# A four-part GNN and FFN stack: the last layer's routed f32 products become three f16 products of split operands, with the summed and split weights prepared in the first layer

**Profile.** The page is one execution under the profiler, slowest core; times in us unless marked ns, Lnnn a source line. Parts: engine busy times, 40 slices in busy tenths (PEclk is TensorE's granted clock), DMA queues, the critical chain, the costliest instruction groups (busy, mean ns, idle before and its releaser), DMA issues.

```text
span 891.3 us, 22490 instructions
## 1 busy us (share of the span) xinstructions
PE 794.5 (89%) x6665; PEld 652.3 (73%) x6665; DVE 635.8 (71%) x2253; ACT 557.9 (63%) x1232; POOL 506.6 (57%) x697
## 2 busy tenths in 40 slices
PE   2999998999789996887998879499999999999987
PEld 2888886888678884655776655278878887887986
DVE  5658888788888776885778985386777767654663
ACT  0747766777567775655776642356767676766674
POOL 2324787888678777485055777787766632111220
PEclk9979999999999999999999999699999999999999
DMA  9713435051418214687888859667777866534453
GB/s 375 297 49 142 183 129 214 28 220 49 193 44 304 78 40 159 186 269 229 243 242 239 235 156 391 238 203 249 247 270 240 275 230 218 186 96 120 133 176 119
DMA packets 107322, 171.40 MB, mean 192 GB/s; under 512 B 10788, under 2 KB 73828, under 8 KB 105668
## 3 DMA queue, kind: packets, MB, share of 16 engines
q1 hardware_dynamic: 99012, 153.18, 51.2%
q0 software_dynamic: 8192, 16.79, 6.1%
HBM read 134.51 MB, written 29.39 MB: 184 GB/s over the span
## 4 chain that ended last, share of the span: by engine, by line
PE 56%; DVE 14%; POOL 13%; issue 9%; ACT 3%; DMA 2%; SPq 1%; DVEq 1%; ACTq 1%; POOLq 0%
PE ps L1289 11%; PE ps L1187 9%; PE ps L1584 6%; PE ps L795 5%; PE ps L811 4%; POOL expert_rows L537 4%; POOL work L1014 4%; PE ps L1606 3%; PE ps L1302 3%; PE ps L1279 3%; PE ps L1594 3%; PE ps L783 2%; PE ps L1600 2%; POOL work L1502 1%; PE ps L1203 1%
## 5 line engine op out<-in xcount | busy, mean ns | idle before, releaser
L1014 POOL DMA_INDIRECT work<-expert_out,work x128 | 145.3, 1135 | 41.0 <-issue 33.1
L537 POOL DMA_INDIRECT expert_rows<-work x128 | 136.4, 1065 | 43.4 <-issue 28.9
L1584 PE MATMUL ps<-work,adjT 128*128 128x129 f32 x1024 | 133.5, 285 | 9.1 <-DVE work L1387 9.1
L1289 PE MATMUL ps<-tables,espace 128*128 128x128 f32 x1024 | 133.1, 276 | 3.4 <-DVE espace L1235 1.8
L1584 PEld LDWEIGHTS ps<-work,adjT 128*128 128x128 f32 x1024 | 124.3, 198 | 9.1 <-issue 9.1
L1187 PE MATMUL ps<-adjT,work 128*128 128x512 f32 x256 | 124.3, 610 | 4.2 <-DVE work L1055 4.2
L1289 PEld LDWEIGHTS ps<-tables,espace 128*128 128x128 f32 x1024 | 124.3, 192 | 4.3 <-issue 2.2
L1252 POOL TENSOR_SCALAR work<-work 128x1 f32<-128x1 f32 x64 | 18.9, 296 | 136.2 <-DVE work L1239 73.2
L823 ACT ACTIVATE adjT<-ps,eb 128x512 f32<-128x512 f32 x92 | 58.2, 684 | 54.6 <-PE ps L795 50.7
L1270 ACT ACTIVATE tables<-ps,btab 128x128 f32<-128x128 f32 x256 | 79.5, 366 | 20.6 <-issue 10.6
L1235 DVE TENSOR_TENSOR espace<-espace,ws 128x512 f32<-128x512 f32 x128 | 82.0, 681 | 10.3 <-DMA espace<-in_wr 10.3
(11 more groups left out here) (192 smaller groups left out, 1759.0 us busy)
## 6 DMA issues: line engine op xcount, KB each, us to landing
adjT<-in_adjT SPq DMA_DIRECT2D x65, 512.0 KB, 5.6
espace<-in_wr SPq DMA_DIRECT2D x64, 512.0 KB, 4.5
adjT<-in_adjT SPq DMA_DIRECT2D x7, 4096.0 KB, 14.3
adjT<-expert_rows SPq DMA_DIRECT2D x46, 256.0 KB, 3.1
expert_out<-work SPq DMA_DIRECT2D x46, 256.0 KB, 3.5
work<-espace SPq DMA_DIRECT2D x46, 128.0 KB, 3.1
expert_rows<-work SPq DMA_DIRECT2D x18, 256.0 KB, 3.0
espace<-s_out_rows SPq DMA_DIRECT2D x8, 512.0 KB, 6.2
```

Source lines behind the costliest of these rows:

```text
L537: G.indirect_dma_start(xs_rows, bass.IndirectOffsetOnAxis(slot[:, ring, k, i:i + 1], 0), zhl[:, ring, i, :], None).then_inc(r_scat[phase(t ...
L1014: G.indirect_dma_start(yg[:, par, i, k, :], None, y_rows[q], bass.IndirectOffsetOnAxis(places[:, par, i, k:k + 1], 0)).then_inc(c_gath[par ...
L1289: mm = M.matmul(ps[:, D_H[l + 1], c * P:(c + 1) * P], wr[:, t.n % WRR, l, k * HE + c * P:k * HE + (c + 1) * P], hD[l][:, t.s % 2, k * P:(k ...
L1584: mm = M.matmul(ps[:, t.s % 2, 0:D + 1], adjT[:, p, i, m * P:(m + 1) * P], xn[:, p * TB + m, :], start=(m == 0), stop=(m == TB - 1))
```

**Old kernel.**

| what | value |
|---|---|
| measured, median of 3 | 896.05 us (896.04 to 899.28) |
| profiled execution, own time / span | 893.21 / 891.3 us |
| busy PE, DVE, ACT, POOL | 794.5, 635.8, 557.9, 506.6 us |
| granted clock, mean | 0.979 of full speed |

**Task.**

```python
# x: 8 x 1024 x 128, adj: 8 x 1024 x 1024; all f32
x = x + gnn0(layernorm(x), adj)      # agg = eps*x + adj @ x; W1 (128->512), rmsnorm, silu, W2
x = x + moe(layernorm(x))            # 8 experts, top 2, 128->256->128, gelu
x = x + gnn1(layernorm(x), adj)      # normalized Laplacian, W_self, W_neigh, softplus
x = x + ffn1(layernorm(x))           # the last layer, below

def ffn1(x, route_id, Wi, bi, Wr, br, Ws, bs, Wo, bo):   # 64 blocks of 128 tokens
    h = relu(x @ Wi.T + bi)                              # 128 -> 256
    for l in range(2):
        shared = h @ Ws[l, 0].T + bs[l, 0]               # 256 -> 256
        routed = h @ Wr[l, e].T + br[l, e]               # e = route_id of the block, 16 experts
        h = relu(shared + routed + h)
    return h @ Wo.T + bo                                 # 256 -> 128
```

**Modification.** The 16 experts' weights plus the shared weights are computed once each, during stage A: from its step 10 on, one expert per step. GpSimd adds the shared weights to expert e in step 10+e, ScalarE rounds 16 times the sum to f16 in step 11+e, and DVE takes the f16 remainder in step 12+e. SyncE stores both halves in DRAM and then loads expert e+2 into the buffer that came free. Adjacency loads of graphs 2 and 3 stand in this queue behind experts 6 and 14. In stage D the two f16 halves are loaded (as many bytes as the f32 weights before), DVE splits the activations of each of the two layers, and TensorE forms three f16 products for each f32 product. D's lag grows from 7 to 9 steps. In stage C the gathers of later graphs are set one step later, and the softplus sum is put together in another order. Some semaphores are merged, with the same waits.

```diff
-LAG_D = 7
+LAG_D = 9
...
+        WROW = L1 * HB * HE
+        wst = espace[:, 2 * E * HE:3 * E * HE].rearrange("p (k w) -> p k w", k=2)
+        weff = nc.dram_tensor("routed_weights", [P, E1, 2 * WROW], F16, kind="Internal").ap()
...
+        whl = [eb2.rearrange("p e d -> p (e d)").bitcast(F16), tables[:, TABLES - WROW:TABLES].bitcast(F16)]
...
+        W_AT = 10
+
+        def routed(tile, lag):
+
+            t = tile(W_AT + lag)
+            return t.n if t and t.n < E1 else None
+
+        def routed_pool(pool, tile):
+
+            G = nc.gpsimd
+            if (e := routed(tile, 0)) is not None:
+                pool.wait_ge(w_load[e % 2], 16 * (e // 2 + 1) + (16 if e % 2 == 0 else 0))
+                if e == 0:
+                    for l in range(L1):
+                        for c in range(HB):
+                            w = ws[:, l * HB + c, c * P:(c + 1) * P]
+                            G.tensor_tensor(w, w, ident[:], ALU.add).then_inc(w_sum, 1)
+                    pool.wait_ge(w_sum, L1 * HB)
+                G.tensor_tensor(wst[:, e % 2], wst[:, e % 2], ws[:].rearrange("p a h -> p (a h)"), ALU.add).then_inc(w_sum, 1)
+
+        def routed_act(act, tile):
+
+            if (e := routed(tile, 1)) is not None:
+                act.wait_ge(w_sum, L1 * HB + e + 1)
+                if e >= 2:
+                    act.wait_ge(w_store[e % 2], 16 * (e // 2))
+                nc.scalar.activation(whl[e % 2][:, 0:WROW], wst[:, e % 2], ACT.Copy, scale=WSCALE).then_inc(w_hi, 1)
+
+        def routed_dve(dve, tile):
+
+            if (e := routed(tile, 2)) is not None:
+                dve.wait_ge(w_hi, e + 1)
+                nc.vector.scalar_tensor_tensor(whl[e % 2][:, WROW:2 * WROW], wst[:, e % 2], WSCALE, whl[e % 2][:, 0:WROW],
+                                               ALU.mult, ALU.subtract).then_inc(w_lo, 1)
+
+        def routed_load(sp, e):
+
+            sp.dma_start(wst[:, e % 2].rearrange("p (l w) -> p l w", l=L1), in_ap["wr"][:, :, e]).then_inc(w_load[e % 2], 16)
+
+        def routed_store(sp, e):
+
+            sp.wait_ge(w_lo, e + 1)
+            sp.dma_start(weff[:, e], whl[e % 2]).then_inc(w_store[e % 2], 16)
+            if e + 2 < E1:
+                routed_load(sp, e + 2)
...
-        wr = wc([WRR, L1, HB * HE])
+        wr = wc([WRR, 2, L1, HB, HE], F16)
+        h_hl = [w.bitcast(F16).rearrange("p (b a c) -> p b a c", b=2, a=2) for w in (w2[:].rearrange("p c d -> p (c d)"), rmsw[:])]
...
-        LAG_GATHER = 5
+        LAG_GATHER, LATE_GATHER = 5, 4
...
-                    sp.dma_start(wr[:, t.n % WRR], in_ap["wr"][:, :, bass.ds(e, 1)].rearrange("p l a h -> p l (a h)")).then_inc(d_wr[t.n % WRR], 16)
+                    sp.dma_start(wr[:, t.n % WRR].rearrange("p s l a h -> p (s l a h)"), weff[:, bass.ds(e, 1)].rearrange("p e w -> p (e w)")).then_inc(d_wr[t.n % WRR], 16)
...
-            for l in range(L1):
-                for c in range(HB):
-                    k = l * HB + c
-                    V.tensor_tensor(ws[:, k, c * P:(c + 1) * P], ws[:, k, c * P:(c + 1) * P], ident[:], ALU.add)
...
-            if (t := tile(MAIN + 11)) and t.n % HALF == 0:
+            if (t := tile(MAIN + 10)) and t.n % HALF == 0:
                 half = t.n // HALF
-                h = half % 2
-                dve.wait_ge(c_ln, half + 1)
-                V.scalar_tensor_tensor(soft[:, h], ps[:, C_O0 + h], 0.0, soft[:, h], ALU.max, ALU.add).then_inc(c_sp, 1)
+                dve.wait_ge(c_exp, 2 * half + 1)
+                xg = x[:, t.n:t.n + HALF, :].rearrange("p t d -> p (t d)")
+                V.scalar_tensor_tensor(xg, ps[:, C_O0 + half % 2], 0.0, xg, ALU.max, ALU.add).then_inc(c_sp, 1)
             if (t := tile(MAIN + 12)) and t.n % HALF == 0:
                 half = t.n // HALF
+                dve.wait_ge(c_ln, half + 1)
                 dve.wait_ge(c_sp, half + 1)
                 xg = x[:, t.n:t.n + HALF, :].rearrange("p t d -> p (t d)")
                 V.tensor_tensor(xg, xg, soft[:, half % 2], ALU.add).then_inc(c_x, 1)
...
-            if t := tile(7):
+            if t := tile(9):
...
             for l in range(L1):
-                if t := tile(3 + l):
-                    k = t.n % WRR
-                    if l == 0:
-                        dve.wait_ge(d_wr[k], 16 * (t.n // WRR + 1))
-                    w = wr[:, k, l].rearrange("p (c h) -> p c h", c=HB)
-                    V.tensor_tensor(w, w, ws[:, l * HB:(l + 1) * HB], ALU.add).then_inc(d_weff[l], 1)
+                if t := tile(4 + 2 * l):
+                    dve.wait_ge(d_r[l], t.n + 1)
+                    at_least(dve, d_h[l + 1], t.n - 1)
+                    h, hl = hD[l][:, t.s % 2], h_hl[l][:, t.s % 2]
+                    V.tensor_copy(hl[:, 0], h).then_inc(d_split[l], 1)
+                    dve.wait_ge(d_split[l], 2 * t.n + 1)
+                    V.tensor_tensor(hl[:, 1], h, hl[:, 0], ALU.subtract).then_inc(d_split[l], 1)
...
             for l in range(L1 + 1):
-                if t := tile(3 + l):
+                if t := tile(3 + 2 * l):
                     if l:
                         e = act.value_load(route[0:1, t.n:t.n + 1], min_val=0, max_val=E1 - 1)
                     act.wait_ge(d_h[l], t.n + 1)
-                    at_least(act, d_h[l + 1] if l < L1 else d_o, t.n - 1)
+                    at_least(act, *((d_split[l], 2 * (t.n - 1)) if l < L1 else (d_o, t.n - 1)))
                     for c in range(HB):
                         bias = bi[:, c:c + 1] if l == 0 else btab[:, (l - 1) * HB + c, bass.ds(e, 1)]
-                        ins = S.activation(hD[l][:, t.s % 2, c * P:(c + 1) * P], ps[:, D_H[l], c * P:(c + 1) * P], ACT.Relu, bias=bias)
+                        ins = S.activation(hD[l][:, t.s % 2, c * P:(c + 1) * P], ps[:, D_H[l], c * P:(c + 1) * P], ACT.Relu, bias=bias,
+                                           scale=1.0 / WSCALE if l else 1.0)
...
             for l in range(L1):
-                if t := tile(4 + l):
-                    pe.wait_ge(d_weff[l], t.n + 1)
-                    pe.wait_ge(d_r[l], t.n + 1)
+                if t := tile(5 + 2 * l):
+                    if l == 0:
+                        pe.wait_ge(d_wr[t.n % WRR], 16 * (t.n // WRR + 1))
+                    pe.wait_ge(d_split[l], 2 * (t.n + 1))
                     at_least(pe, d_r[l + 1], t.n)
                     for c in range(HB):
                         for k in range(HB):
-                            mm = M.matmul(ps[:, D_H[l + 1], c * P:(c + 1) * P], wr[:, t.n % WRR, l, k * HE + c * P:k * HE + (c + 1) * P],
-                                          hD[l][:, t.s % 2, k * P:(k + 1) * P], start=(k == 0), stop=(k == HB - 1))
+                            for n, (w, a) in enumerate(((0, 0), (0, 1), (1, 0))):
+                                mm = M.matmul(ps[:, D_H[l + 1], c * P:(c + 1) * P], wr[:, t.n % WRR, w, l, k, c * P:(c + 1) * P],
+                                              h_hl[l][:, t.s % 2, a, k * P:(k + 1) * P],
+                                              start=(k == 0 and n == 0), stop=(k == HB - 1 and n == 2))
                     mm.then_inc(d_h[l + 1], 1)
...
-            if t := tile(6):
+            if t := tile(8):
...
+            sp.dma_start(ws[:].rearrange("p a h -> p (a h)"), in_ap["ws"]).then_inc(w_load[0], 16)
+            for e in range(2):
+                routed_load(sp, e)
             load(1, 1, True)
...
-            sp.dma_start(iota_t[0:1], in_ap["c_iotat"]).then_inc(r_iota, 16)
...
+            for e in range(E1):
+                routed_store(sp, e)
+                if e in (6, 14):
+                    load(2 + e // 8, e // 8, False)
+            for k in range(2):
+                sp.wait_ge(w_store[k], 16 * E1 // 2)
+            sp.wait_ge(s_prep_v, PREPARED)
+            for dst, name in CONST2:
+                sp.dma_start(dst, in_ap[name]).then_inc(s_const2, 16)
+            for g in range(4, B):
                 load(g, g % 2, False)
-                if g == 3:
-                    sp.wait_ge(s_prep_v, PREPARED)
-                    for dst, name in CONST2:
-                        sp.dma_start(dst, in_ap[name]).then_inc(s_const2, 16)
             pad_tail(sp, 0)
             for e in range(E):
                 pad_expert(sp, 0, e)
@@ -1400,11 +1464,9 @@
 
...
+                routed_dve(dve, tile)
...
+                routed_pool(pool, tile)
...
+                routed_act(act, tile)
```

More of the change, by code:

```diff
@@ L188, in carve @@
                     a = a.bitcast(dt)
-                names = " ".join("abcd"[:len(shape)])
-                return a.rearrange(f"p ({names}) -> p {names}", **dict(zip("abcd", shape)))
+                names = " ".join("abcde"[:len(shape)])
+                return a.rearrange(f"p ({names}) -> p {names}", **dict(zip("abcde", shape)))
             return carve
@@ L214, in build @@
         s_bias = sem("s_bias")
-        s_w1 = sem("s_w1")
         s_prep_v = sem("s_prep_v")
@@ L280, in build @@
         d_zt = sem("d_zt")
```

(67 more changed lines are left out.)

**Estimate beforehand.** TensorE's work was taken to bound the last stage, and a loop through reload, GpSimd and DVE to slow the first layer. 896 - 30 (last stage) + 38 (first layer) = 904 us, range 872 to 926 us.

**Effect.** The kernel now needs 5.5% more time.

The kernel with the change takes 946.03 us (median of 4, 945.2 to 948.89) where the one before, on the same chip, takes 896.43 us: ratio 1.0552, 95% interval 1.0521 to 1.0583. It is slower, as forecast, but by 50 us instead of 8, and 946 us lies outside the range of 872 to 926 us.

The account below looks back on a forecast made before the run.

Parts of the forecast that it names:

- the side: Whole kernel: slower, chance 0.52, against 0.36 for faster by over 0.5% and 0.12 for within 0.5%.
- TensorE is the limit of the last stages: Last stage: TensorE, never idle (100.00 of 100 us), sets the pace, while DVE has room at 65.90.
- that gain: Last stage: routed products fall from 133.1 to about 97 us, lag returns some 5 us; gains about 30 us.
- the two more steps of lag: End of the last stage: two more steps of lag give back some 5 us of the gain.
- a loop: First layer: load, GpSimd's sum and powers, DVE's split take 15 us per two steps; fourteen steps cost 35 us.
- the sum for the first stage: First layer: 35 us for fourteen steps of the loop, some more for the queue, 38 us in all.
- 3 us for the queue: First layer: 4096 KB adjacency loads, 14.3 us each, ahead of expert loads; some more, making 38 us in all.
- the way to the other side: First layer: loop has slack, only DVE's extra work, about 10 us, is paid; near 876 us; faster 0.36.

**Why the prediction was right about the side and wrong about the size.**

**The main cause.** The kernel became 50 us slower (896.43 to 946.03 us) because the first layer now prepares sixteen experts, one per pipeline step, in a chain that runs through the kernel's one DMA queue, GpSimd, ScalarE and DVE and back to the next load. The first stage ends 68.9 us later, all that follows is 16.1 us shorter. A reload is the load of a later expert into a buffer that came free; a remainder is DVE's f16 remainder, a rounding ScalarE's. Taking pieces away one after the other splits the 68.9 us, each piece as the difference between two kernels in how late the first stage ends:

| piece taken away | late by, us | kernel took, us | piece, us |
|---|---|---|---|
| nothing: the kernel with the change | 68.9 | 946.03 | |
| the reloads: GpSimd's sum waits for a reload that is issued only after DVE's remainder | 42.9 | 920.72 | 26.0 |
| GpSimd's sixteen sums too, and with them what they hold up on DVE | 27.3 | 906.75 | 15.6 |
| ScalarE's waits for late stores too: all stores at the end | 11.8 | 889.4 | 15.5 |
| fourteen of the sixteen experts (their roundings and remainders) | 3.9 | 883.58 | 7.9 |

The last of these kernels prepares two experts in full, and what makes its 3.9 us was not taken apart. The order matters. In the changed kernel itself no wait of ScalarE ends with a store, since GpSimd's sum comes later still: the stores have a price only once the reloads are gone. And with the sums alone taken out, 38.6 us come back (the kernel took 910.35 us), and the reloads then cost only 3.0 us. So the dearest thing is the pair of GpSimd's sum and the reload that it waits for: 41.6 us together, where either one without the other costs 15.6 and 3.0 us. With only two experts prepared the kernel took 883.58 us, ratio 0.9885 (0.9853 to 0.9918) to the kernel before: it is the preparation that turns the gain into a loss.

**Right: TensorE is the limit of the last stages, and shorter products shorten them.** TensorE was busy 241.8 of 242.4 us before and is busy 217.8 of 221.1 us now, in windows of 46.75 and 45.75 tiles: 5.19 us a tile became 4.83.

**Too large: that gain, forecast as 30 us net.** It is 16.1 us from the end of the first stage on. The forecast had the routed products shrink by 36 us and gave back 5 us for the two more steps of lag. It took 63 ns for a split f16 product, from other products of the same shape. The two groups of the last stage in the changed kernel, 654.1 to 875.2 us, give 69 ns (74.9 us for 1080):

```profile
L1345 PE MATMUL ps<-w,espace 128*128 128x128 f16 x552 | 38.3, 219 | 0.0
L1345 PE MATMUL ps<-rmsw,espace 128*128 128x128 f16 x528 | 36.6, 219 | 0.0
```

That is 107 us for 1536 in place of 133.1, so 26 us and not 36. TensorE's busy time agrees: 5.17 us a tile before and 4.76 now, 0.41 us less for each of 64 tiles. Of the remaining 10 us, TensorE's idle time in the window makes 2.7 (3.3 after 0.6 us), and the rest is lost where the last stage begins and ends. From the end of the first stage to the first routed product it is 3.7 us longer than before (256.6 after 252.9). From the last aggregate product to the end 68.9 us pass after 67.4, and this end now holds 19 tiles' worth of routed products instead of 17.5. There TensorE also waits for weights of the routed products, which it never does before this end; its products waited 7.8 us (group of the first of the two layers, 875.2 to 944.1 us):

```profile
L1345 PE MATMUL ps<-w,espace 128*128 128x128 f16 x216 | 15.1, 219 | 7.8 <-DMA espace<-routed_weights 7.8
```

**Right: there is a loop.** The forecast named it: expert e+2 is loaded only after DVE has split expert e, GpSimd's sum waits for it in the same step, and GpSimd's powers (the reciprocal roots for the normalisations) stand behind the sum. The timeline shows each link. With the sum moved behind the powers of its next step the first stage ended 54.4 us late in place of 68.9, and the kernel took 934.65 us, 4.8% above the kernel before where the changed one is 5.5% above.

**Wrong: its size, 38 us forecast for 68.9 measured.** This miss and the gain that came out too small both point to the slower side, so the side of the forecast held. The step that failed is the sum for the first stage: 38 us, from 7.4 us per step in place of 4.8 for fourteen steps (35 us; 7.4 gives 36) and 3 us for the queue. The trace has 9.4 us per step (DVE's L1504, once per tile, 30 to 180 us, sixteen in 150 us; before, eleven in 50 us):

```profile
L1504 DVE SCALAR_TENSOR_TENSOR work<-ps,work,rmsw 128x512 f32<-128x512 f32 x16 | 12.0, 749 | 26.8 <-POOL work L1558 26.8
```

Three things were missing or too small in it, the loop, what the sum holds up and the first reloads. A fourth, the stores, shows its price only in kernels without reloads.

- The loop was counted as two steps long, 15 us. Where it is, the figure is right: three pairs of intervals between reloads took 14.6, 15.7 and 15.2 us. But from 103.9 us on, in every fourth step the router's normalisation on DVE needs a power that GpSimd computes in that same step, behind the sum. There the loop closes in one step: 13.2 us from one reload to the next (94.37 to 107.59), with DVE idle 8.13 us, and 13.8 us the next time (129.12 to 142.91). One more interval of 13.5 us (71.12 to 84.64) holds the router's weight preparation, where DVE waits 5.0 us for TensorE, as it did before the change (5.9 us).
- GpSimd's sum takes 2.35 us of GpSimd (the forecast's 2 was near), but it also stops some operations of DVE until it ends: in the changed kernel eight of them, 15.5 us longer together. The forecast gave it no cost but its length.
- The stores, although in the changed kernel the wait for the sum covers them. ScalarE may not overwrite a buffer before its store has landed. In the kernel without sums and reloads one store landed after 9.8 us, behind the loads of the start, and one after 10.6 us, behind an adjacency load of 4096 KB, instead of 3.2 to 3.7 us; ScalarE waited 14.9 us for the two. Issuing all stores at the end took 15.5 us off (906.75 to 889.4 us). The forecast had the queue delay loads, with 3 us for it.
- The first reloads went out at 38.0 us, behind the first stage's own loads. Expert 2 landed after 9.2 us instead of 4.5, and DVE stood idle 13.2 us, its longest wait in the stage.

**Wrong: the way to the other side.** It said that if the loop had slack, only DVE's extra work would be paid, 10 us, and the time would be 876 us. The price of that work was about right: fourteen roundings and remainders cost 7.9 us, and a kernel that keeps just sixteen of these, with the stores at the end, took 889.4 us, 0.5% less than the one before (ratio 0.9949, 0.9931 to 0.9968). The slack is what the stage did not have.

**What stays open.** With one expert in two steps and nothing left out the kernel took 925.26 us and was still 45.1 us late. With the sum moved to DVE in that kernel, 922.94 us. So the round trip was not all, and moving the work did not help. In the first of the two, GpSimd waited only 13.3 us for reloads, but its sums made fifteen operations of DVE 27.7 us longer; in the second, the sums took 19.5 us of DVE and waited 16.7 us for loads. How the 45 us divide into these and the rest was not tried. TensorE's granted clock was 0.79 of full speed (between its levels of 1.2 and 2.4 GHz) from 30 to 170 us, against 0.95 before, while TensorE was busy 93 instead of 131 us; with the stores at the end it was 0.95 again. The three dearest products of the first stage were busy 13.3 us longer than before (136.7 for 133.5, 76.2 for 68.7, 56.7 for 54.1 us). How much of that delayed the stage was not separated from the waits that came with the lower clock.

**What to carry to other kernels.**

Work "beside" a pipeline is priced by its loops, not by its busy time: follow each buffer from load to the operation that frees it, and see in which step the next load may go out and who stands behind the engine that waits for it. Write down for every engine what else it owes in the same step; one step in four with a dependency inside the step can break the slack of the others. Ask of every engine that shares the work what its long operation holds up on another engine. Stores that must land before a buffer is used again belong in the sum, with the largest transfer ahead of them in their queue.

**What the runs showed of the hardware.**

A wide operation of GpSimd stops certain operations of DVE until it ends. Four kernels have all sixteen sums on GpSimd: the changed one, and those with no reloads, with one expert in two steps, and with the sum one step later. Of the operations of DVE that began inside a sum, more than 0.1 us before its end, all 32 normalisations (TENSOR_SCALAR, SBUF to SBUF, f32) and all 11 128x128 subtractions of two SBUF operands were held to its end. The 31 SCALAR_TENSOR_TENSOR operations with one operand in PSUM were not held once (0.34 to 0.75 us, their usual length). This is the normalisation, view of one source line, 20 to 170 us of the changed kernel:

```profile
L1509 DVE TENSOR_SCALAR work<-x,work x17: 335/346/2482, 25.0 to 168.0; 128x128 f32<-128x128 f32 x17
```

The Trainium skill says as much in "SBUF — State Buffer", section "SBUF: two separate sides": a GpSimd operation that reads SBUF and a VectorE operation with two SBUF inputs, or in a two-port mode, contend for a shared pair of ports, and the one that comes first keeps it for its whole instruction. The trace agrees with it: a subtraction of two SBUF operands took 2.49 us instead of 0.29 when it began just after a sum.

The same 128x1024 f32 sum took 2.35 us on GpSimd and 1.22 us on DVE, a ratio of 1.93. The Trainium skill, "GPSIMD Engine Reference", section "Elementwise — side-by-side cycle accounting", gives 1.96 for such a sum of 2048 elements; the runs agree.
